# The first gelu pair of the FFN moves from the row-max stage to score units 15 and 16

### What does this kernel compute?

```python
def layer(h, p):
    wq, bq_, wk, bk_, wv, bv_, wo, bo_, w1, b1_, w2, b2_, g1, be1, g2, be2 = p
    q, k, v = ...                     # h @ w + b, split into heads
    scores = jnp.einsum('bhqd,bhkd->bhqk', q, k) * scale
    scores = scores * smask           # smask[i, j] = (i & j) == 0
    a = jax.nn.softmax(scores, axis=-1)
    att = jnp.einsum('bhqk,bhkd->bhqd', a, v)
    att = att.transpose(0, 2, 1, 3).reshape(Bx, Sx, Dx) @ wo + bo_
    h = _ln(h + att, g1, be1)
    ff = jax.nn.gelu(h @ w1 + b1_, approximate=False) @ w2 + b2_
    h = _ln(h + ff, g2, be2)
    return (h, None)
```

### Which lines change?

The step `up00` moves on TensorE from behind the first row-max transposes to behind score unit 15. The step `gelu00` moves on ScalarE from behind the copy of unit 17 to behind the copy of unit 16. The steps `up01` and `gelu01` keep their places. In the tail that runs by itself after the last iteration the order stays the same.

```diff
--- before.py
+++ after.py
@@ -402,9 +402,9 @@
 
         DEN_AFTER, SPREAD_AFTER = 0, 2
         REC_AFTER, NORM_ATT_AFTER = 0, 2
-        PE_SLOT = {4: ["project0"], 6: ["mean0"], 8: ["var0"]}
+        PE_SLOT = {4: ["project0"], 6: ["mean0"], 8: ["var0"], 15: ["up00"]}
         DVE_SLOT = {4: ["add_att"], 6: ["centre0"], 8: ["norm0"]}
-        ACT_SLOT = {6: ["square0"], 8: ["log0", "rstd0"], 9: ["affine0"]}
+        ACT_SLOT = {6: ["square0"], 8: ["log0", "rstd0"], 9: ["affine0"], 16: ["gelu00"]}
 
 
         PE_EXP_SLOT = {1: ["up10"], 3: ["up11"], 5: ["down1"], 7: ["mean2"], 9: ["var2"]}
@@ -633,8 +633,6 @@
                 for cols in TILE_COLS[4:]:
                     last = nc.tensor.transpose(ring[:, 0, cols], q_t[:, cols], ident[:])
                 last.then_inc(s_rtr, 1)
-                if with_tail:
-                    tail(it - 1, "up00")
                 pe.wait_ge(s_free, ONE + it * SUNITS + SUNITS)
                 if with_tail:
                     tail(it - 1, "up01")
@@ -691,7 +689,7 @@
             for u in range(SUNITS):
                 for step in PE_SLOT.get(u, ()):
                     tail(ITERS - 1, step)
-            for step in ("up00", "up01", "down0") + sum((tuple(v) for v in PE_EXP_SLOT.values()), ()):
+            for step in ("up01", "down0") + sum((tuple(v) for v in PE_EXP_SLOT.values()), ()):
                 tail(ITERS - 1, step)
 
 
@@ -869,8 +867,7 @@
                             tail(it - 1, step)
 
                 if with_tail:
-                    for step in ("gelu00", "gelu01"):
-                        tail(it - 1, step)
+                    tail(it - 1, "gelu01")
                 act.wait_ge(s_m, it * M_STEPS + M_STEPS)
                 A(e_tok[:], q_t[:].rearrange("p (g l) -> p g l", l=LO)[:, :, 0], ACT.Exp, scale=-1.0).then_inc(s_etok, 1)
                 act.wait_ge(s_b, it * 2 + 2)
@@ -902,7 +899,7 @@
             for u in range(SUNITS):
                 for step in ACT_SLOT.get(u, ()):
                     tail(ITERS - 1, step)
-            for step in ("gelu00", "gelu01") + sum((tuple(v) for v in ACT_EXP_SLOT.values()), ()):
+            for step in ("gelu01",) + sum((tuple(v) for v in ACT_EXP_SLOT.values()), ()):
                 tail(ITERS - 1, step)
 
             base = PRE_LN + ITERS * ITER_LN
```

### What did one profiled run look like?

One profiled execution on the slowest core, in us unless ns is written; L12 is line 12 of the kernel. 1 busy time (PEld: TensorE's weight loads), 2 busy tenths in 40 slices (PEclk: granted clock), 3 DMA queues, 4 the chain that ended last, 5 costly groups with the idle time before them and its releaser, 6 DMA issues.

```text
span 3269.8 us, 155211 instructions
## 1 busy us (share of the span) xinstructions
PE 2899.8 (89%) x67324; PEld 1905.3 (58%) x67324; DVE 2453.0 (75%) x8607; ACT 1884.5 (58%) x2133; POOL 1464.7 (45%) x2621
## 2 busy tenths in 40 slices
PE   5789998989999998899999899899899989864998
PEld 3656666666665665666666566566666656622333
DVE  3878788778788787878878878787787887826444
ACT  5455665666675665566566566556666656543222
POOL 2545544643753654464374365446437436500000
PEclk8899999999999999999999999999999999976999
DMA  3001001101100100110110110011011011020000
GB/s 111 4 24 45 30 18 45 45 3 45 45 20 28 45 30 18 45 35 14 45 45 10 38 45 24 25 45 36 12 45 45 10 38 36 24 82 0 7 10 10
DMA packets 54544, 105.00 MB, mean 32 GB/s; under 512 B 6768, under 2 KB 34800, under 8 KB 53920
## 3 DMA queue, kind: packets, MB, share of 16 engines
q1 hardware_dynamic: 50464, 82.98, 7.4%
q10 hardware_dynamic: 3456, 12.58, 1.4%
HBM read 66.18 MB, written 29.36 MB: 29 GB/s over the span
## 4 chain that ended last, share of the span: by engine, by line
PE 55%; DVE 26%; ACT 10%; issue 8%; POOL 1%; DMA 1%; SPq 0%; DVEq 0%; POOLq 0%; ACTq 0%
PE acc L662 19%; PE ring L621 12%; DVE red L1042 10%; PE ring L573 5%; DVE red L1110 4%; ACT score L864 4%; PE red L567 3%; DVE score L1082 2%; PE ring L584 2%; PE acc L749 2%; PE ring L738 2%; PE ring L739 2%; PE acc L601 1%; ACT L767 1%; PE ring L513 1%
## 5 line engine op out<-in xcount | busy, mean ns | idle before, releaser
L1289 POOL TENSOR_TENSOR q_t<-q_t,score 128x32 f32<-128x32 f32 (+5 forms) x2304 | 998.8, 434 | 180.5
L621 PE MATMUL ring<-big 32*32 32x64 f32 (+5 forms) x26688 | 870.2, 283 | 105.8 <-ACT score L864 65.9
L662 PEld LDWEIGHTS acc<-score,big 32*32 32x32 f32 x37440 | 774.8, 135 | 303.1 <-issue 247.5
L662 PE MATMUL acc<-score,big 32*32 32x128 f32 (+6 forms) x37440 | 904.3, 248 | 43.0 <-issue 40.9
L1042 DVE TENSOR_TENSOR red<-red,score 128x32 f32<-128x32 f32 (+5 forms) x2520 | 759.5, 301 | 156.0 <-ACT score L864 84.6
L621 PEld LDWEIGHTS ring<-big 32*32 32x32 f32 x26688 | 631.0, 135 | 364.8 <-issue 313.0
L864 ACT ACTIVATE score<-ring 128x1024 f32<-128x1024 f32 (+3 forms) x456 | 420.0, 938 | 494.6 <-PE ring L621 494.3
L1082 DVE TENSOR_TENSOR score<-ring,score 128x64 f32<-128x64 f32 (+6 forms) x3312 | 662.5, 274 | 0.8
L884 ACT ACTIVATE score<-score 128x1024 f32<-128x1024 f32 (+3 forms) x456 | 430.3, 969 | 274.5 <-DVE score L1082 264.4
L1274 POOL TENSOR_TENSOR n_t<-big,n_t 128x1024 f32<-128x1024 f32 x24 | 56.9, 2371 | 943.1 <-ACT n_t L879 943.1
L1264 POOL TENSOR_TENSOR big<-big 128x512 f32<-128x512 f32 x240 | 301.8, 1258 | 267.5 <-DMA v_scratch<-big 250.6
(11 more groups left out here) (194 smaller groups left out, 2853.3 us busy)
## 6 DMA issues: line engine op xcount, KB each, us to landing
wb_s<-in_wb SPq DMA_DIRECT2D x24, 581.0 KB, 4.8
h_in<-h_scratch SPq DMA_DIRECT2D x24, 512.0 KB, 3.6
v_scratch<-big SPq DMA_DIRECT2D x24, 512.0 KB, 2.7
big<-v_scratch SPq DMA_DIRECT2D x384, 32.0 KB
res<-h_scratch SPq DMA_DIRECT2D x24, 512.0 KB, 3.6
h_scratch<-att ACTq DMA_DIRECT2D x24, 512.0 KB, 3.3
wa_s<-in_wa SPq DMA_DIRECT2D x24, 193.5 KB, 2.4
score<-in_x_t SPq DMA_DIRECT2D x8, 512.0 KB, 6.2
```

Of the source, the lines that this page charges most:

```text
L621: last = mm(view_block(dst[p, c:c + n], rs), kd[p, :, j], view_queries(qry[p, :], rs), start=True, stop=True)
L662: last = mm(view_queries(acc[p, :], rs), vd[p, :, j], view_block(score[p, col + off:col + off + n], rs), start=(j == 0), stop=(j == LAST_H ...
L1289: P.tensor_tensor(r, r, s, ALU.add).then_inc(s_den, 1)
```

### What were the times without the change?

| | before |
|---|---|
| median of 3 runs | 3266.38 us (3265.70 to 3270.81) |
| the profiled execution's own time | 3271.56 us |
| its span in the trace | 3269.8 us |
| mean granted TensorE clock | 0.962 of full speed |
| PE (TensorE) busy | 2899.8 us (89%) |
| DVE (VectorE) busy | 2453.0 us (75%) |
| ACT (ScalarE) busy | 1884.5 us (58%) |
| POOL (GpSimd) busy | 1464.7 us (45%) |

### Faster or slower?

Change in run time: +2.4%.

The change makes the kernel slower: 3342.30 us against 3266.04 us (medians of 6 runs each; 3336.04 to 3351.71 against 3257.38 to 3270.81), a ratio of 1.0238 with a 95% interval of 1.0216 to 1.0259. The profiled execution took 3338.73 us, with a span of 3336.9 us, against 3269.8 us of before. So the medians differ by 76 us and the two profiles by 67 us; the profiled execution of before was itself 5 us above the median.

A forecast was written before the change was run, and what follows sets the result against it. TensorE was taken to bound the end of the score stage, so work ahead of unit 17's copy lies on the path. 23 x 3.2 us is 74 us, less a few us for gaps: 3338 us, range 3308 to 3350.

The forecast's parts named there:

- `up00` takes 1.88 us, and units 16 and 17 end 1.88 us later: End of the score stage on TensorE: no wait there hides `up00`, so both units end 1.88 us later.
- the gelu block holds the copy of unit 17 a further 1.3 us: ScalarE after unit 16's copy: table load and two gelus hold unit 17's copy 1.3 us more, starting 3.2 us later.
- what is removed gives almost nothing back: Row-max stage: `up00` and the gelus ran beside VectorE's path there, so removing them saves almost nothing.
- The fallback that the forecast set as its low end: End of score stage: gelus do not hold the copy back, only 1.88 x 23 = 43 us remain, giving 3310 us.
- The number of table loads: ScalarE: the number stays the same, provided that the copy runs under the gelu table.

The follow-up runs named there:

- TensorE's half alone: Against the kernel before, only `up00` moved behind score unit 15; `gelu00` stayed behind the copy of unit 17: 3325.93 us against 3260.04, ratio 1.0200.

### Why the forecast total held and two of its steps did not

The forecast was 3338 us, with 3308 to 3350 as its range, and the kernel took 3342.3. The direction holds, and so does its reason, that work was set ahead of the last score units, onto the path. That the total came so close is luck: a hold taken too small met a give-back and a clock cost that were taken as nothing. In what follows units 15, 16 and 17 are the last three score units of an iteration; TensorE computes a unit and ScalarE copies it. `up00` and `up01` are the first two pairs of up products of the FFN, and the gelu block is the load of the gelu table with the first pair of gelus. The row-max stage follows the copy of unit 17.

**The main cause, measured.** Work was moved from a stage in which TensorE and ScalarE had idle time into a stretch in which the chain of waits runs through both. Of the 76 us, TensorE's two float32 products ahead of unit 16 are the largest part: with them alone, and their old place filled with two products whose results nobody used so that the clock stayed full, the kernel took 3303.2 us against 3269.1, a ratio of 1.0116, which is 34 us by the medians and 38 us by the ratio. ScalarE's gelu block ahead of the last copy costs 24 us net: put alone into the kernel before, it gave 3283.8 us against 3260.0. The lower TensorE clock in the row-max stage costs the rest, 11 to 17 us: with two such unused products in TensorE's wait ahead of `up01` the full change took 3325.8 us (ratio 1.0204), not 3342.3 (ratio 1.0238). The intervals of these two ratios overlap, but the traces part them: the row-max segment took 6.54 us in all 23 iterations with the fill, and 7.31 us on average without it.

**Step "`up00` takes 1.88 us, and units 16 and 17 end 1.88 us later": right in its mechanism, and a little large.** The copy of unit 16 starts 3.97 us behind that of unit 15, not 2.25: 1.72 us.

**Step "the gelu block holds the copy of unit 17 a further 1.3 us": the hold is there, its size is wrong.** It rested on a misread row. The row of ScalarE at 1510.00 us with x2 and 1.25 us was taken for the copy of unit 17 alone, and the copy at 1507.73 us for that of unit 16; they were units 16 and 17 together, and unit 15. Unit 17 has only 200 columns (copy of 0.34 us), and TensorE has it ready almost at once, so hardly anything of the table load of 1.28 us and the gelus of 1.26 us was hidden behind its products. The hold was 2.48 us (from the copy of unit 16 to that of unit 17, 3.49 us against 1.01).

**Step "what is removed gives almost nothing back": wrong twice.** First, the hold itself gives time back. The forecast took VectorE to be waiting for the copy of unit 17; in fact it had then only just received unit 16, and its wait that ended at 1511.05 us was for the copy of that unit, which began at 1510.00 us. While the copy of unit 17 is held, VectorE finishes the maxima of unit 16; from the start of the copy of unit 17 to the merge of the two maxima buffers it needed 2.44 us before and 0.98 us after. The segment from that copy to the end of the row-max stage fell from 8.05 to 6.53 us at full clock, so of the hold of 2.48 us about 1.0 us remained. Second, what is removed was worth something: `up00` behind the first transposes had kept TensorE busy. Without it TensorE waited 2.08 us for the held copy, its granted clock fell to half in this stage in 17 of 23 iterations (before: 1 of 23), and there `up01` took up to 3.78 us instead of 1.98 and the segment up to 7.97 us instead of 6.53. The mean cost was 7.31 - 6.53 = 0.8 us per iteration. The fallback that the forecast set as its low end, that only TensorE's part remains and gives 3310 us, shows the same gap: with TensorE's half alone the kernel took 3325.9 us, and 3303.2 us only when the old place of `up00` was filled. Between these two the intervals of the ratios do not touch (1.0177 to 1.0223, and 1.0092 to 1.0140), so the clock's part is shown by the times as well.

Together: 1.72 + 2.48 - 1.52 + 0.78 = 3.46 us per iteration, times 23 is 80 us, where the forecast had 3.2 us and 74. The medians show 76 us and the profiles 67. In the profiles the rest of the iteration took 0.64 us less after than before; the profiled execution of before was 5 us above its median, and it held more half-clock time in that part (4.4 against 3.6 us per iteration). That this accounts for the 0.64 us was not tested.

**The clock.** In the iteration read above the granted clock was 1.00 up to and in TensorE's wait and 0.60 on average over the 4 us behind it (half clock, 1.2 GHz, for most of them), and with the wait filled no row-max stage of the 23 had half clock. By the Trainium skill, page "TensorE: Matmul & The Clock Gate", section "Part 1: The HAM clock gate", the low clock is the default state and activity releases it. The runs agree: two products whose results nobody used took the row-max stages with half clock from 17 to 0 in the full change, and from 18 to 0 with TensorE's half alone.

**The number of table loads.** The forecast took the number of table loads to stay the same, provided that the copy of unit 17 runs under the gelu table. It did: the copy follows the gelu with no load between them, and the number of ScalarE instructions, loads included, is 2133 in both profiles. The Trainium skill, page "ScalarE: Activation LUTs", section "Table sets: the hidden batching unit", says that cheap functions such as copy are part of every table set; the trace agrees.

### What carries over to other kernels?

A row that merges two instructions must be taken apart (by its count and its shapes) before times are laid over it: which unit a copy belongs to decided here what could hide behind it. Work that runs in waits off the critical path is nearly free there, and on TensorE it can be worth more than nothing: before it is moved out, look at the granted clock of the stretch that it leaves, and price the emptied stage as well as the filled one. A hold ahead of the last, short step of a stage costs less than its length if the engine behind it has a backlog to work off (here 1.0 of 2.5 us).

### What did the runs show of the hardware beyond expectation?

- TensorE's granted clock fell to half behind waits of 1 to 2 us. In the full change TensorE stood 0.90 and 2.08 us; with TensorE's half alone it stood 0.91, 1.40, 0.67 and 0.67 us between short groups, and the clock fell in 18 of 23 row-max stages. With the fills in place waits of up to 0.90 us remained and the clock stayed full. The same waits did not bring a fall each time: in the full change the wait ahead of `up01` was 2.08 or 2.09 us in all 23 iterations, and the clock fell in 17 of them. What decides between the iterations was not taken apart.
- At half clock a record of a float32 product of 512 columns took up to 1.22 us against 0.59 us, and the eight records of the down products took 4.56 us against 3.60 where only a part of them ran at half clock.
- The switch to the gelu table cost its 1.28 us and nearly nothing else: in the trace of after the copy of unit 16 ended 0.02 us ahead of the load at 1545.21 us, and the gelu began at 1546.51. The Trainium skill, page "ScalarE: Activation LUTs", section "What ACT_TABLE_LOAD costs", gives about 1283 ns for the load, as here, and about 1380 ns more for a drain; that second part does not show here, and the measurement decides.
